# An eight-core block chain: x moves into the second MoE's PSUM sums, and the first LoRA LayerNorm reads PSUM

## The chip, the cores and the metric

The kernel runs on all 8 cores of one Trainium2 chip. Two cores work on each of the four batch entries: both compute the whole of the first four layers for it, and each its own half of the queries in the last two. Nothing is exchanged between cores. The metric is the device time in microseconds of the slowest core; the profile is of the core that was slowest in the profiled execution, core 6.

## The reference

For each of 4 batch entries there is x of 256 tokens by 256 channels, float32. Six residual steps follow one another:

```
x = x + 0.5 * MoE(layernorm(x))           # 16 experts of width 176, top 4 of 2 groups, and a shared expert of 352
x = x + RoPE_attention(layernorm(x))      # 16 heads, causal
x = x + 0.5 * MoE(layernorm(x))           # the same weights again
x = x + 0.5 * LoRA_MoE(layernorm(x))      # a base product, 8 experts of rank 16, top 2
x = x + landmark_attention(layernorm(x))
x = x + 0.5 * LoRA_MoE(layernorm(x))      # the same weights again

MoE(x): scores = sigmoid(x @ gate.T); keep the best 4 in the best 2 of 4 groups, weights scaled to sum 1
        y = sum over kept experts of weight * (silu(x @ W1.T) * (x @ W3.T)) @ W2.T
        z = (silu(x @ Ws1.T) * (x @ Ws3.T)) @ Ws2.T;   result y + z
```

## The kernel before

Tokens lie in two tiles of 128 (q = 0, 1), channels in two halves of 128 (k = 0, 1). Each engine has its program written out by hand, stage after stage, and waits on semaphores; there is no scheduler. TensorE runs all stages in one queue, and so does each other engine.

**The MoE stage.** The hidden width is cut into 25 chunks (CH) of 128 rows: chunks 0 to 2 are the shared expert, the others routed. For float32 accuracy in bfloat16, each weight and each activation is a high part and a low part, and each product is three (high by high, high by low, low by high). `up(c)` makes the two up projections of chunk c (12 products of 128x256, L530), ScalarE takes silu, VectorE multiplies and makes the low part `glo`, ScalarE the high part `ghi`, and `down(c)` (6 products, L582) adds the result into `psY`, two PSUM banks, which hold the sums of both token tiles over all chunks. `first_up` is chunk 0, written out by itself since x arrives in halves.

**Splitting weights in the first MoE.** The SyncE queue loads the chunks, 384 KB each, into ten staging slots. ScalarE makes the high part `w_hi` (L1391), GpSimd the low part `w_lo` in three pieces of 256 columns per chunk (L1377), except for two chunks: VectorE makes both parts of chunk 1 (L1408, L1412) and the low part of chunk 12. Semaphore `vector_split` counts VectorE's; TensorE's `up_high(1)` waits for its first count, which comes after the low part. In the first MoE, TensorE issues `up_high(c + 1)` ahead of `up_low(c)`; a slot is loaded again when its chunk is split. The weights stay in SBUF and the second MoE splits none.

**x in the first and in the second MoE.** In the first, two float32 products with twice the identity (`ident2`, L516) put 2x into `psY` ahead of all others, so that half the sums is the new x: the next LayerNorm reads `psY` directly with eps scaled by 4, and ScalarE copies x out meanwhile (`take_x`, L310). In the second, `psY` begins with down(0), ScalarE copies x from the projection's PSUM after the two `xT_hi` copies, and at the end VectorE makes x + 0.5 psY (L388, two instructions), after which the first LoRA LayerNorm reads x in SBUF.

**LayerNorm.** `ln_vector` on VectorE: statistics (L239, one per tile), aggregation (L242), then centring of tile 0, variance plus eps (L245), centring of tile 1 (both L255). GpSimd raises the variance to the power -1/2 (L273). TensorE fills the time with `keep_warm`, products of 128x512 whose result is dropped (L280): 11 before the second MoE, 10 before the first LoRA stage, and one (WARM_COPY) behind the transposes. Then it transposes the centred tiles (L296). In the second MoE the transposes are products with a diagonal of the roots (L293), so they also wait for GpSimd's power and for VectorE's `root_diagonal` (L331). ScalarE (`xT_hi`, L468; `take_xT`, L313) and VectorE (L337, L304) copy the transposed halves out, and the stage's first products follow (L530; L1323 in LoRA).

Of the kernel before, what the change touches and what calls it, by code (L numbers as in the profile page):

```python
# [27 lines left out]
NT = SEQ // P  # L28
# [94 lines left out]
def build(nc, x_in, gate_in, wall_in, wmisc_in, cf_in, cb_in, out):  # L123
    with ExitStack() as ctx:
# [87 lines left out]
        def is_split(eng, c, part=3):  # L212

            if c == BY_VECTOR:
                eng.wait_ge(vector_split, 1)
            elif c == LOW_BY_VECTOR:
                eng.wait_ge(vector_split, 2)
            else:
                eng.wait_ge(w_lo_done, 3 * (c - (c > BY_VECTOR) - (c > LOW_BY_VECTOR)) + part)
# [14 lines left out]
        def ln_vector(dve, S, src, ready, n=NT, order=range(NT), scale=1, normalise=True):  # L234
# [12 lines left out]
            if normalise:  # L247
                var_with_eps()
                root_ready(dve, S)
            for q in range(n):  # L250
                mean = mv[:, 2 * q:2 * q + 1]
                if normalise:
                    centred = nc.vector.tensor_scalar(tile(xn, q), src[q], mean, rstd[:, q:q + 1], ALU.subtract, ALU.mult)
                else:
                    centred = nc.vector.tensor_scalar(tile(xn, q), src[q], mean, None, ALU.subtract)  # L255
                centred.then_inc(S["xn"], 1)
                if q == 0 and not normalise:
                    var_with_eps()
# [23 lines left out]
        def ln_tensor(pe, S, psT, n=NT):  # L282
# [15 lines left out]
            if warm:  # L298
                keep_warm(WARM_COPY)
# [26 lines left out]
        def moe_vector(dve, S, src, ready, order=range(NT), split_high=lambda: None, split_low=lambda: None):  # L326
            ln_vector(dve, S, src, ready, order=order, normalise=S is moe[0])
# [55 lines left out]
            if S is moe[0]:  # L383
                return
# [71 lines left out]
        def moe_scalar(act, S, split):  # L456
# [12 lines left out]
            if S is moe[1]:  # L469
                take_x(act, S, NT, rope, [(tile(x, q), rope_core.psP[q]) for q in range(NT)])  # L470
# [36 lines left out]
        def moe_tensor(pe, S):  # L507
            lag = LAG[moe.index(S)]

            def add_x():  # L510

                for q in range(NT):
                    pe.wait_ge(ld_x[q], 16)
                pe.wait_ge(ident2_set, 1)
                for q in range(NT):
                    nc.tensor.matmul(psY[q], ident2, tile(x, q), start=True, stop=False, skip_group_check=True)  # L516
# [59 lines left out]
            def down(c):  # L576
# [3 lines left out]
                for q in range(NT):  # L580
                    for n, (g, w) in enumerate(((ghi_s, w_hi), (ghi_s, w_lo), (glo_s, w_hi))):
                        mm = nc.tensor.matmul(psY[q], tile(g[s], q, P), w[:, at],  # L582
                                              start=(S is moe[1] and c == n == 0),
# [6 lines left out]
            if S is moe[0]:  # L590
                add_x()
            first_up()
            for c in range(CH):
# [7 lines left out]
                if S is moe[1] and c == 2:  # L601
                    pe.wait_ge(rope["x_new"], NT)
# [656 lines left out]
        lora_psT, psL, psHid, psUp, psHW = bank[6:8], bank[0], bank[2], (bank[1], bank[3]), bank[4:6]  # L1259
        lw = w_("lora").rearrange("p (k n) -> p k n", k=KT)  # L1260

        def lora_vector(dve, S, src, ln_src, ready, n):
            ln_vector(dve, S, ln_src, ready, n, normalise=False)
            take_xT(nc.vector.tensor_copy, dve, S, lora_psT, 1, n)
# [33 lines left out]
            if n == 1:  # L1298
                dve.wait_ge(mark["x_new"], 1)
# [5 lines left out]
        def lora_scalar(act, S, n):  # L1305
            take_xT(act_copy, act, S, lora_psT, 0, n)
# [10 lines left out]
        def lora_tensor(pe, S, n):  # L1317
            ln_tensor(pe, S, lora_psT, n)
# [47 lines left out]
        def _(pool):  # L1366
# [3 lines left out]
            ln_pool(pool, moe[0])  # L1370
            for n, c in enumerate(c for c in range(CH) if c != BY_VECTOR):
# [3 lines left out]
                for m in range(3):  # L1375
                    at = slice(c * CW + m * D, c * CW + (m + 1) * D)
                    nc.gpsimd.tensor_tensor(w_lo[:, at], tile(w_stage[c % STAGES], m), w_hi[:, at],  # L1377
                                            ALU.subtract).then_inc(w_lo_done, 1)
# [24 lines left out]
        def _(dve):  # L1403
            at = slice(BY_VECTOR * CW, (BY_VECTOR + 1) * CW)

            def split_high():
                dve.wait_ge(ld_w[BY_VECTOR], 16)
                link.free(nc.vector.tensor_copy(w_hi[:, at], w_stage[BY_VECTOR]))  # L1408

            def split_low():  # L1410
                link.wait()
                nc.vector.tensor_tensor(w_lo[:, at], w_stage[BY_VECTOR], w_hi[:, at], ALU.subtract).then_inc(vector_split, 1)  # L1412
# [6 lines left out]
            lora_vector(dve, lora[0], x[:, :], [tile(x, q) for q in range(NT)], after(dve, moe[1]), NT)  # L1419
# [94 lines left out]
```

## Time and profile before

| | us |
|---|---|
| median of 3 runs | 204.26 (204.22 to 205.97) |
| the profiled execution's own time | 203.18 |
| its span on core 6, the slowest | 201.4 |
| spans of the 8 cores | 199.6 to 201.4 |
| TensorE busy | 182.6 (91%) |
| VectorE busy | 135.7 (67%) |
| ScalarE busy | 104.7 (52%) |
| GpSimd busy | 62.4 (31%) |

The stages on core 6, by the first statistics instruction of each LayerNorm: the first MoE to 62.9 us, RoPE attention to about 99, the second MoE to 154, the first LoRA stage to 164, landmark attention to 191.5, the second LoRA stage to the end. A span runs from the first to the last instruction of a core; the time of an execution is about 1.8 us longer than the slowest span. The median lies 1.08 us above the profiled execution. In a timeline row of several instructions (xN) the length is from the first start to the last end. A product of 128x256 is shown with some 0.27 us, since its passage through the array counts, but at full clock the next one starts 0.11 us after it.

### The profile page before, as it was taken

What the parts mean: (1) busy time and instruction counts of PE and PEld (TensorE: products, weight loads), DVE (VectorE), ACT (ScalarE), POOL (GpSimd) and SP (SyncE); (2) the same over time, 40 slices, a digit from 0 to 9 for tenths busy, and PEclk for the clock granted to TensorE, in tenths of its full rate; (3) what the DMA queues carried; (4) which work ended last, traced back from release to release, by engine and by line L of the source; (5) the groups of instructions that cost most, each with busy time, mean ns of one, the idle gap of its engine ahead of it and who ended that gap; (6) DMA issues with size and microseconds to landing.
All of it is one profiled execution on the core that took longest, in us unless ns stands there. A gap on an engine that the chain in (4) does not pass through costs nothing.

```text
span 201.4 us, 4246 instructions; the slowest of 8 cores (199.6 to 201.4 us)
## 1 busy us (share of the span) xinstructions
PE 182.6 (91%) x1601; PEld 139.9 (69%) x1601; DVE 135.7 (67%) x375; ACT 104.7 (52%) x245; POOL 62.4 (31%) x94
## 2 busy tenths in 40 slices
PE   7699899999999999898989999999999988898772
PEld 2368788888885455676568888888887746357640
DVE  2667878757577679996548468556466478888561
ACT  2377786776545177996336244433333104579320
POOL 0589999999941014000000000000000104700010
PEclk9979999999999999999999999999999999999998
DMA  5999968899000000000000000000000000000000
GB/s 103 282 293 334 352 219 225 240 262 308 7 0 3 0 0 2 3 0 3 0 5 0 3 0 0 3 0 0 5 0 0 3 0 0 0 3 0 3 0 28
DMA packets 4772, 13.54 MB, mean 67 GB/s; under 512 B 656, under 2 KB 1296, under 8 KB 4624
## 3 DMA queue, kind: packets, MB, share of 16 engines
q1 hardware_dynamic: 4752, 13.27, 22.3%
q8 instruction: 13, 0.21, 0.4%
q14 instruction: 7, 0.06, 0.1%
HBM read 13.14 MB, written 0.13 MB: 66 GB/s over the span
## 4 chain that ended last, share of the span: by engine, by line
PE 63%; DVE 19%; ACT 8%; issue 5%; DMA 3%; SPq 1%; POOL 0%; DVEq 0%; ACTq 0%
PE pp L530 31%; PE pp L582 15%; ACT scratch L756 3%; DMA scratch<-in_wall 3%; PE pp L280 3%; ACT scratch L765 2%; DVE scratch L722 2%; PE pp L1008 2%; DVE nmax L716 2%; PE pp L877 1%; DVE xn L255 1%; PE pp L822 1%; DVE stats L239 1%; PE pp L792 1%; PE pp L835 1%
## 5 line engine op out<-in xcount | busy, mean ns | idle before, releaser
L530 PE MATMUL pp<-xT_hi,w_hi 128*128 128x256 bf16 x200 | 51.3, 278 | 1.1 <-DVE w_lo L1412 0.5
L530 PE MATMUL pp<-xT_lo,w_hi 128*128 128x256 bf16 x200 | 51.0, 278 | 0.0
L1377 POOL TENSOR_TENSOR w_lo<-scratch,w_hi 128x256 bf16<-128x256 f32 x69 | 48.7, 742 | 2.8 <-ACT w_hi L1391 2.8
L530 PE MATMUL pp<-xT_hi,w_lo 128*128 128x256 bf16 x200 | 42.4, 274 | 0.4 <-POOL w_lo L1377 0.3
L273 POOL TENSOR_TENSOR lnt<-lnt 128x2 f32<-128x2 f32 (+1 forms) x6 | 4.1, 689 | 114.8 <-DVE lnt L245 114.8
L478 ACT ACTIVATE silu<-pp 128x256 f32<-128x256 f32 x50 | 18.9, 380 | 31.1 <-PE pp L530 31.1
L352 DVE TENSOR_TENSOR QKT<-silu,pp 128x256 f32<-128x256 f32 x44 | 18.4, 419 | 21.5 <-ACT silu L478 21.3
L582 PE MATMUL pp<-w_hi,ghi 128*128 128x256 bf16 x100 | 27.2, 272 | 0.9 <-DVE glo L364 0.9
L364 DVE TENSOR_TENSOR glo<-g,ghi 128x256 bf16<-128x256 f32 x50 | 26.4, 528 | 1.5 <-ACT ghi L487 1.2
L582 PE MATMUL pp<-w_hi,glo 128*128 128x256 bf16 x100 | 27.2, 272 | 0.0
L582 PE MATMUL pp<-w_lo,ghi 128*128 128x256 bf16 x100 | 27.2, 272 | 0.0
L487 ACT ACTIVATE ghi<-g 128x256 bf16<-128x256 f32 x50 | 20.6, 411 | 11.2 <-DVE g L357 8.6
L530 PEld LDWEIGHTS pp<-xT_hi,w_hi 128*128 128x128 bf16 x200 | 19.6, 99 | 4.8 <-ACT xT_hi L468 1.0
L1391 ACT ACTIVATE w_hi<-scratch 128x768 bf16<-128x768 f32 x24 | 19.9, 834 | 4.5 <-DMA scratch<-in_wall 4.5
L530 PEld LDWEIGHTS pp<-xT_hi,w_lo 128*128 128x128 bf16 x200 | 19.7, 99 | 3.3 <-POOL w_lo L1377 0.9
L530 PEld LDWEIGHTS pp<-xT_lo,w_hi 128*128 128x128 bf16 x200 | 19.9, 100 | 2.6
L357 DVE TENSOR_TENSOR g<-QKT,pp 128x256 f32<-128x256 f32 x44 | 18.2, 414 | 5.1 <-PE pp L606 5.1
L756 ACT ACTIVATE scratch<-pp,nmax 128x256 f32<-128x256 f32 (+1 forms) x48 | 17.5, 493 | 3.0 <-DVE nmax L716 3.0
L280 PE MATMUL pp<-w_hi 128*128 128x512 bf16 x71 | 18.1, 379 | 0.0
L716 DVE TENSOR_REDUCE nmax<-pp 128x4 f32<-128x1024 f32 (+1 forms) x12 | 12.4, 1039 | 2.8 <-PE pp L822 2.6
L835 PE MATMUL pp<-cf,scratch 128*128 128x128 f32 x80 | 12.0, 278 | 1.6 <-DVE scratch L722 1.5
L722 DVE TENSOR_TENSOR scratch<-pp,scratch 128x512 bf16<-128x512 f32 x20 | 13.0, 683 | 0.4 <-ACT scratch L765 0.2
(190 smaller groups left out, 283.8 us busy)
## 6 DMA issues: line engine op xcount, KB each, us to landing
scratch<-in_wall SPq DMA_DIRECT2D x25, 384.0 KB, 6.9
wm<-in_wmisc SPq DMA_DIRECT2D x1, 2312.0 KB, 14.1
cf<-in_const_f SPq DMA_DIRECT2D x1, 353.0 KB, 5.5
x<-in_x SPq DMA_DIRECT2D x2, 128.0 KB, 2.8
cb<-in_const_bf SPq DMA_DIRECT2D x1, 224.0 KB, 6.4
out<-x_own SPq DMA_DIRECT2D x1, 128.0 KB, 2.0
cf<-in_const_f SPq DMA_DIRECT2D x1, 72.0 KB, 3.3
gate<-in_gate SPq DMA_DIRECT2D x1, 16.0 KB, 4.9
```

The lines of the kernel that those rows point to most:

```text
L280: nc.tensor.matmul(ps, src[:, 0:P], src[:, P:P + 512], start=True, stop=True)
L352: nc.vector.tensor_tensor(u_s[n % (2 * SLOTS)], silu_s[n % SLOTS], h3(n), ALU.mult).then_inc(S["h_free"], 1)
L357: nc.vector.tensor_tensor(g_s[n % SLOTS], u_s[n % (2 * SLOTS)], psC, ALU.mult).then_inc(S["g"], 1)
L364: nc.vector.tensor_tensor(glo_s[s], g_s[n % SLOTS], ghi_s[s], ALU.subtract).then_inc(S["glo"], 1)
L478: nc.scalar.activation(silu_s[n % SLOTS], h1(n), ACT.Silu).then_inc(S["silu"], 1)
L487: nc.scalar.activation(ghi_s[n % G_SLOTS], g_s[n % SLOTS], ACT.Copy).then_inc(S["ghi"], 1)
L530: return nc.tensor.matmul((h1(c), h3(c))[m], w[:, at], xs[:, k * SEQ:(k + 1) * SEQ], start=first, stop=last, skip_group_check=(c == 0 or S ...
L582: mm = nc.tensor.matmul(psY[q], tile(g[s], q, P), w[:, at], start=(S is moe[1] and c == n == 0), stop=(c == CH - 1 and n == 2), skip_group ...
L722: nc.vector.tensor_tensor(PT_lo[m % 4], psPT[m % 3], PT_hi[m % 4], ALU.subtract).then_inc(S["PT_lo"], 1)
L756: e = nc.scalar.activation(Pr[q][:, (2 * a + c) * nk:(2 * a + c + 1) * nk], psS[q][:, a * 512 + c * nk:a * 512 + (c + 1) * nk], ACT.Exp, b ...
L1377: nc.gpsimd.tensor_tensor(w_lo[:, at], tile(w_stage[c % STAGES], m), w_hi[:, at], ALU.subtract).then_inc(w_lo_done, 1)
L1391: nc.scalar.activation(w_hi[:, c * CW:(c + 1) * CW], w_stage[c % STAGES], ACT.Copy).then_inc(w_hi_done, 1)
```

## The change

Four edits. In the second MoE, x is added by TensorE: `add_x` puts 2x into `psY` with two float32 identity products, tile 1 between the two halves of `first_up` and tile 0 ahead of `first_up`; for this ScalarE copies x ahead of `xT_hi`, each tile as soon as VectorE has centred it; the single warm product behind the transposes goes, and so does TensorE's wait for x at chunk 2. Its LayerNorm makes variance plus eps ahead of both centrings. VectorE's two closing instructions (L388) go, the first LoRA LayerNorm reads `psY` with eps scaled by 4, its transposes go to banks 4 and 5, and ScalarE copies x out of `psY`, halved, after its `xT` copy. In the first MoE, chunk 1 is shared: VectorE counts its high part by itself, which is what `up_high(1)` waits for, and makes the low part of the first 512 columns; GpSimd makes the last 256, right after chunk 0.

```diff
             if c == BY_VECTOR:
-                eng.wait_ge(vector_split, 1)
+                eng.wait_ge(vector_split, 2)
+                if part == 3:
+                    eng.wait_ge(w_lo_done, 4)
...
+            if root_first:
+                var_with_eps()
             for q in range(n):
...
-            if warm:
+            if warm and S is not moe[1]:
                 keep_warm(WARM_COPY)
...
-            dve.wait_ge(rope["x_new"], NT)
-            for q in range(NT):
-                dve.wait_ge(S["y"], q + 1)
-                nc.vector.scalar_tensor_tensor(tile(x, q), psY[q], 0.5, tile(x, q), ALU.mult, ALU.add).then_inc(S["x_new"], 1)
...
+            if S is moe[1]:
+                for q in range(NT):
+                    act.wait_ge(S["xn"], q + 1)
+                    nc.scalar.activation(tile(x, q), rope_core.psP[q], ACT.Copy).then_inc(rope["x_new"], 1)
             split(range(0, 1))
...
-            if S is moe[1]:
-                take_x(act, S, NT, rope, [(tile(x, q), rope_core.psP[q]) for q in range(NT)])
...
+                    if S is moe[1] and k == 0:
+                        add_x(range(1, NT))
                 logits()
...
-            if S is moe[0]:
-                add_x()
+            add_x(range(NT) if S is moe[0] else range(1))
             first_up()
...
-                if S is moe[1] and c == 2:
-                    pe.wait_ge(rope["x_new"], NT)
...
         def lora_scalar(act, S, n):
-            take_xT(act_copy, act, S, lora_psT, 0, n)
+            take_xT(act_copy, act, S, lora_psT[S], 0, n)
+            if S is lora[0]:
+                take_x(act, S, n, moe[1], [(tile(x, q), psY[q]) for q in range(NT)], 0.5)
...
                 for m in range(3):
...
+                    low(c, m)
+                if n == 0:
+                    pool.wait_ge(vector_split, 1)
+                    low(BY_VECTOR, 2)
...
-            lora_vector(dve, lora[0], x[:, :], [tile(x, q) for q in range(NT)], after(dve, moe[1]), NT)
+            lora_vector(dve, lora[0], x[:, :], psY, lambda k: dve.wait_ge(moe[1]["y"], k + 1), NT)
```

**TensorE at the head of the second MoE, before.** `x,ident` is the identity product, `w_hi` 128x512 the warm ones.

```order
L280 MATMUL pp<-w_hi 128x512 x11
L293 MATMUL pp<-root_diagonal,xn 128x128 x4
L280 MATMUL pp<-w_hi 128x512
L530 MATMUL pp<-xT_hi,w_hi 128x256 x2
L530 MATMUL pp<-xT_hi,w_lo 128x256 x2
L530 MATMUL pp<-xT_hi,w_hi 128x256 x2
L530 MATMUL pp<-xT_hi,w_lo 128x256 x2
L525 MATMUL pp<-gate,xTf 128x16 x4
```

And in the changed kernel:

```order
L284 MATMUL pp<-w_hi 128x512 x11
L297 MATMUL pp<-root_diagonal,xn 128x128 x4
L519 MATMUL pp<-x,ident 128x256
L533 MATMUL pp<-xT_hi,w_hi 128x256 x2
L533 MATMUL pp<-xT_hi,w_lo 128x256 x2
L519 MATMUL pp<-x,ident 128x256
L533 MATMUL pp<-xT_hi,w_hi 128x256 x2
L533 MATMUL pp<-xT_hi,w_lo 128x256 x2
L528 MATMUL pp<-gate,xTf 128x16 x4
```

One identity product takes the place of the single warm product, the other stands between the halves of chunk 0.

**VectorE from the end of the second MoE into the first LoRA stage, before.**

```order
L364 TENSOR_TENSOR glo<-g,ghi 128x256 x2
L388 SCALAR_TENSOR_TENSOR x<-pp,x 128x256 x2
L239 BN_STATS stats<-x 128x6 x2
L242 BN_AGGR mv<-stats 128x2 x2
L255 TENSOR_SCALAR xn<-x,mv 128x256
L245 TENSOR_SCALAR lnt<-mv 128x2
L255 TENSOR_SCALAR xn<-x,mv 128x256
```

And in the changed kernel:

```order
L368 TENSOR_TENSOR glo<-g,ghi 128x256 x2
L241 BN_STATS stats<-pp 128x6 x2
L244 BN_AGGR mv<-stats 128x2 x2
L259 TENSOR_SCALAR xn<-pp,mv 128x256
L247 TENSOR_SCALAR lnt<-mv 128x2
L259 TENSOR_SCALAR xn<-pp,mv 128x256
```

The two instructions that made x are gone, and the statistics and the centring read PSUM (pp) instead of x.

## Rows read from the trace of the kernel before

**Rows 1.** The page, section 1: busy us, share of span, number of instructions.

```profile
PE 182.6 (91%) x1601; PEld 139.9 (69%) x1601; DVE 135.7 (67%) x375; ACT 104.7 (52%) x245; POOL 62.4 (31%) x94
```

**Rows 2.** The list of cores: span, mean granted clock of TensorE.

```profile
core 0: 201.1 us, clock 0.987
...
core 6: 201.4 us, clock 0.988
core 7: 200.9 us, clock 0.994
```

**Rows 3.** Core 6 from 12 to 16 us: length, busy PE, PEld, DVE, ACT, POOL, PEclk, DMA, GB/s.

```profile
12.00:16.00 4.00, 4.00 (x22) 2.96 (x23) 2.04 (x13) 3.30 (x5) 4.00 (x7) 0.57 0.96 303
```

**Rows 4.** Timeline of core 6, first MoE: start, length, instruction, [idle before, releaser].

```profile
9.81 1.22 DVE L342 TENSOR_TENSOR xT_lo<-xTf,xT_hi 128x256 bf16<-128x256 f32 x2
10.90 0.60 PE L530 MATMUL pp<-xT_lo,w_hi 128*128 128x256 bf16 x4
11.38 46.50 POOL L1377 TENSOR_TENSOR w_lo<-scratch,w_hi 128x256 bf16<-128x256 f32 x66 [0.96 <-ACT w_hi L1391]
11.96 0.28 PE L530 MATMUL pp<-xT_hi,w_hi 128*128 128x256 bf16 x1 [0.46 <-DVE w_lo L1412]
16.02 0.39 ACT L478 ACTIVATE silu<-pp 128x256 f32<-128x256 f32 x1 [0.69 <-PE pp L530]
...
58.76 0.60 PE L530 MATMUL pp<-xT_hi,w_lo 128*128 128x256 bf16 x4
```

**Rows 5.** Timeline of core 7, same place, where GpSimd has no pause.

```profile
10.02 1.70 DVE L342 TENSOR_TENSOR xT_lo<-xTf,xT_hi 128x256 bf16<-128x256 f32 x2
11.77 0.39 PE L530 MATMUL pp<-xT_lo,w_hi 128*128 128x256 bf16 x2 [0.29 <-DVE xT_lo L342]
15.51 0.38 ACT L478 ACTIVATE silu<-pp 128x256 f32<-128x256 f32 x1 [0.47 <-PE pp L530]
```

**Rows 6.** Timeline of core 4, ScalarE, silu of chunk 1.

```profile
14.78 0.38 ACT L478 ACTIVATE silu<-pp 128x256 f32<-128x256 f32 x1
```

**Rows 7.** Timeline of core 6, head of the second MoE.

```profile
98.80 2.54 PE L280 MATMUL pp<-w_hi 128*128 128x512 bf16 x11
99.75 0.48 DVE L255 TENSOR_SCALAR xn<-pp,mv 128x256 f32<-128x256 f32 x1
100.16 0.16 DVE L245 TENSOR_SCALAR lnt<-mv 128x2 f32<-128x2 f32 x1
101.15 0.48 DVE L331 TENSOR_SCALAR root_diagonal<-cf,lnt 128x128 f32<-128x128 f32 x2 [0.45 <-POOL lnt L273]
101.58 1.13 PE L293 MATMUL pp<-root_diagonal,xn 128*128 128x128 f32 x8 [0.24 <-DVE root_diagonal L331]
102.30 0.38 ACT L468 ACTIVATE xT_hi<-pp 128x256 bf16<-128x256 f32 x1 [2.79 <-PE pp L293]
102.55 0.38 PE L280 MATMUL pp<-w_hi 128*128 128x512 bf16 x1
103.55 0.65 ACT L310 ACTIVATE x<-pp 128x256 f32<-128x256 f32 x2
103.71 0.39 PE L530 MATMUL pp<-xT_hi,w_hi 128*128 128x256 bf16 x2 [0.34 <-ACT xT_hi L468]
```

**Rows 8.** Chain of waits: float32 product x by identity in RoPE attention (two products).

```profile
94.72 0.96 PE pp L1038 x4
```

**Rows 9.** Timeline of core 6, second MoE's end and first LoRA stage.

```profile
153.82 0.76 DVE L388 SCALAR_TENSOR_TENSOR x<-pp,x 128x256 f32<-128x256 f32 x2 [1.59 <-PE pp L582]
153.87 2.32 PE L280 MATMUL pp<-w_hi 128*128 128x512 bf16 x10
155.89 0.35 DVE L255 TENSOR_SCALAR xn<-x,mv 128x256 f32<-128x256 f32 x1
156.03 0.81 PE L296 MATMUL pp<-cf,xn 128*128 128x128 f32 x4
...
158.86 0.61 ACT L1310 ACTIVATE lsmall<-pp,lsmall,lnt 128x8 f32<-128x8 f32 x2 [1.82 <-DVE lsmall L1275]
```

More of the change, by code:

```diff
@@ L232, in variances, with ln_vector @@
             return mv[:, :].rearrange("p (t k) -> p t k", k=2)[:, 0:n, 1]
-        def ln_vector(dve, S, src, ready, n=NT, order=range(NT), scale=1, normalise=True):
+        def ln_vector(dve, S, src, ready, n=NT, order=range(NT), scale=1, normalise=True, root_first=False):
             for k, q in enumerate(order[:n]):
@@ L256, in ln_vector @@
                 centred.then_inc(S["xn"], 1)
-                if q == 0 and not normalise:
+                if q == 0 and not (normalise or root_first):
                     var_with_eps()
@@ L326, in moe_vector @@
         def moe_vector(dve, S, src, ready, order=range(NT), split_high=lambda: None, split_low=lambda: None):
-            ln_vector(dve, S, src, ready, order=order, normalise=S is moe[0])
+            ln_vector(dve, S, src, ready, order=order, normalise=S is moe[0], root_first=S is moe[1])
             if S is moe[1]:
@@ L508, in moe_tensor, with add_x @@
             lag = LAG[moe.index(S)]
-            def add_x():
-                for q in range(NT):
-                    pe.wait_ge(ld_x[q], 16)
+            def add_x(tiles=range(NT)):
+                for q in tiles:
+                    if S is moe[0]:
+                        pe.wait_ge(ld_x[q], 16)
+                    else:
+                        pe.wait_ge(rope["x_new"], q + 1)
                 pe.wait_ge(ident2_set, 1)
-                for q in range(NT):
+                for q in tiles:
                     nc.tensor.matmul(psY[q], ident2, tile(x, q), start=True, stop=False, skip_group_check=True)
@@ L582, in down @@
                         mm = nc.tensor.matmul(psY[q], tile(g[s], q, P), w[:, at],
-                                              start=(S is moe[1] and c == n == 0),
+                                              start=False,
                                               stop=(c == CH - 1 and n == 2), skip_group_check=True)
@@ L1256, in mark_pool @@
             nc.gpsimd.tensor_tensor(x_own, x_own, own_a, ALU.add).then_inc(S["x_own"], 1)
-        lora_psT, psL, psHid, psUp, psHW = bank[6:8], bank[0], bank[2], (bank[1], bank[3]), bank[4:6]
+        lora_psT, psL, psHid, psUp, psHW = {lora[0]: bank[4:6], lora[1]: bank[6:8]}, bank[0], bank[2], (bank[1], bank[3]), bank[4:6]
         lw = w_("lora").rearrange("p (k n) -> p k n", k=KT)
         def lora_vector(dve, S, src, ln_src, ready, n):
-            ln_vector(dve, S, ln_src, ready, n, normalise=False)
-            take_xT(nc.vector.tensor_copy, dve, S, lora_psT, 1, n)
+            ln_vector(dve, S, ln_src, ready, n, scale=2 if S is lora[0] else 1, normalise=False)
+            take_xT(nc.vector.tensor_copy, dve, S, lora_psT[S], 1, n)
             root_ready(dve, S)
@@ L1297, in lora_vector @@
                                         tile(wn, q, LE).unsqueeze(2).broadcast_to([P, LE, LR]), ALU.mult).then_inc(S["hw"], 1)
-            if n == 1:
-                dve.wait_ge(mark["x_new"], 1)
+            dve.wait_ge(*((mark["x_new"], 1) if n == 1 else (moe[1]["x_new"], NT)))
             for q in range(n):
@@ L1370, in _, with low @@
             ln_pool(pool, moe[0])
+            def low(c, m):
+                at = slice(c * CW + m * D, c * CW + (m + 1) * D)
+                nc.gpsimd.tensor_tensor(w_lo[:, at], tile(w_stage[c % STAGES], m), w_hi[:, at],
+                                        ALU.subtract).then_inc(w_lo_done, 1)
             for n, c in enumerate(c for c in range(CH) if c != BY_VECTOR):
@@ L1403, in _ @@
         def _(dve):
-            at = slice(BY_VECTOR * CW, (BY_VECTOR + 1) * CW)
+            chunk = slice(BY_VECTOR * CW, (BY_VECTOR + 1) * CW)
+            up_part = slice(BY_VECTOR * CW, BY_VECTOR * CW + 2 * D)
             def split_high():
                 dve.wait_ge(ld_w[BY_VECTOR], 16)
-                link.free(nc.vector.tensor_copy(w_hi[:, at], w_stage[BY_VECTOR]))
+                nc.vector.tensor_copy(w_hi[:, chunk], w_stage[BY_VECTOR]).then_inc(vector_split, 1)
             def split_low():
-                link.wait()
-                nc.vector.tensor_tensor(w_lo[:, at], w_stage[BY_VECTOR], w_hi[:, at], ALU.subtract).then_inc(vector_split, 1)
+                dve.wait_ge(vector_split, 1)
+                nc.vector.tensor_tensor(w_lo[:, up_part], w_stage[BY_VECTOR][:, 0:2 * D], w_hi[:, up_part],
+                                        ALU.subtract).then_inc(vector_split, 1)
             nc.vector.memset(zeros, 0.0).then_inc(warm_up, 1)
```

11 lines of the change are left out of this document (3 added, 8 removed).

## The prediction, made before the changed kernel ran

> **What bounds the kernel now.** The page comes first: TensorE is busy 91% of the span and VectorE 67% [rows 1]. Inside an MoE nothing but TensorE's own queue matters, so an edit pays only at the joints, where TensorE's next useful product waits for another engine. The list of cores comes second, since the slowest core is the time: core 6 at 201.4 us, then core 0 at 201.1 and core 7 at 200.9 [rows 2]. Third come the timelines around the three places that the change touches: chunk 1 in the first MoE, the head of the second MoE, the start of the first LoRA stage. At each the reader should look for the row of TensorE with a releaser in brackets, and for warm products, which fill a wait and hide it, but also hold the queue until they are done.
>
> **Chunk 1 in the first MoE.** On core 6, up_high(1) starts at 11.96, released by the low part of chunk 1 [rows 4]. Its last predecessors are the four products that start at 10.90 and take 0.11 each, so TensorE could take it at 11.33: 0.63 us are lost. In the changed kernel it waits for the high part alone, which VectorE finished ahead of xT_lo. But GpSimd now works in the pause that it had before 11.38 [rows 4]: it was free at 11.38 - 0.96 = 10.42 and one piece takes 46.50 / 66 = 0.70, so it runs to 11.12, during VectorE's second xT_lo. On core 6 the two xT_lo take 1.22 together, the first beside GpSimd, the second in its pause: with 0.41 for the second, 0.81 for the first. On core 7, where GpSimd has no pause, they take 1.70, which is 0.85 each [rows 5]. So xT_lo ends at 10.62 + 0.85 = 11.47 instead of 11.03. On core 7 the products that wait for it start 0.05 behind its end and hold TensorE for two slots of 0.11: up_high(1) then starts at 11.47 + 0.05 + 0.22 = 11.74. The gain is 0.22 us. Bounds: +0.63 if xT_lo keeps its 0.41, and -0.1 if GpSimd's piece first waits for xT_lo (10.62) and holds VectorE for 0.70 before the second (11.32 + 0.41 + 0.27 = 12.0). I take 0.22, by core 7's row, the nearest case.
>
> The Trainium skill (SBUF — State Buffer, "Who interferes with whom") says that a VectorE instruction with two SBUF inputs and a GpSimd instruction that reads SBUF share a read port under an exclusive lock: whichever issues first holds it, the other blocks fully. By that rule the second xT_lo ends at 11.12 + 0.41 = 11.53, a gain of 0.16, or at the lower bound above. Core 7's 0.85 against 0.41 is what such a lock would leave.
>
> Is this on the path? silu of chunk 1 on ScalarE waited 0.69 us for TensorE on core 6 [rows 4] and 0.47 on core 7 [rows 5]; behind it stand ghi(0), glo(0), the routing and down(1). So gains up to 0.69 pass through. On core 4 there was no such wait [rows 6]: its gain is nothing, but core 4 is not the slowest. GpSimd's extra piece is free: it fits in the pause on core 6, and where there is none it moves the last w_lo from 11.38 + 46.50 = 57.88 to 58.58, still ahead of the products of chunk 24 at 58.76 [rows 4], of which the up ones need only the piece before. Those move earlier by the gain, which leaves no wait on core 6. SyncE's loads wait for the same splits as before, shifted by less than 0.2. VectorE's shorter low part (512 of 768 columns) ends in time that it idles anyway.
>
> **Head of the second MoE.** Variance moves ahead of the centring. The centring starts at 99.75, variance followed at 100.16, so GpSimd's power, root_diagonal and the transposes come 0.41 earlier: L293 from 101.58 to 101.17 [rows 7]. The 11 warm products allow it: 2.54 with a passage of 0.38 for the last is 10 steps of 0.216, so TensorE is free at 101.17. The transposes hold it 102.55 - 101.58 = 0.97, to 102.14. Then comes x of tile 0. ScalarE copies it after the centring (two copies take 0.65), near 100.7 for tile 0 and 101.1 for tile 1: TensorE doesn't wait. The price of one float32 identity product is 0.96 / 2 = 0.48 [rows 8]: TensorE is free at 102.62, xT_hi of half 0 is ready at 102.30 + 0.38 - 0.41 = 102.27, so nothing waits. Four products of 0.11 bring it to 103.05, x of tile 1 to 103.53; xT_hi of half 1 is ready at 103.71 - 0.41 = 103.30. Half 1 starts at 103.53 against 103.71: **0.18 us** gained. 0.41 earlier, with 0.96 added, is paid by the warm product that goes (0.22) and by idle time (0.51). Bounds: 0.41 if the identity products are hidden entirely, and 0 if they cost 0.57 each. From here TensorE bounds for 50 us, and it carries over. The dropped wait at chunk 2 cost nothing: x was copied by 103.55 + 0.65 = 104.20.
>
> **First LoRA stage.** The two instructions of L388 take 0.76 and go [rows 9]. Centring from PSUM takes 0.48 instead of 0.35 [rows 7, 9], so centring of tile 1 ends near 156.24 - 0.67 + 0.2 = 155.8. The expected 0.5 us do not arrive, though: the ten warm products hold TensorE until 153.87 + 2.32 - 0.38 + 0.22 = 156.03, and the transposes start at 156.03 already [rows 9]. What goes is the wait inside their row: four transposes take 0.81, since that of tile 1 waits for the centring that ends at 156.24. Without it three steps of 0.11 and one passage of 0.27 are 0.60. Gain **0.21 us**; bounds 0 (the row's length is something else) and 0.67 (warm products do not hold). ScalarE's two copies of x cost 0.65 in an idle time of 1.82 before the exponentials [rows 7, 9]: hidden, with over 1 us left even if the rest comes 0.2 earlier.
>
> **Sum.** 0.22 + 0.18 + 0.21 = 0.61 us on core 6, of the profiled 203.18: 202.57. The median shown is 204.26, 1.08 higher, which this profile doesn't explain; the same gain on it gives **203.6 us**.
>
> **Rivals.**
> - *The start gives nothing* (+0.39 us gain only): GpSimd's piece takes the place of the wait, by the lower bound above, or another core without the wait becomes the slowest. For it: the cores differ by DMA arrival, and core 4's ScalarE didn't wait. Against: cores 6, 0 and 7 are the slow ones. 203.9 us. The rule on the lock stands on this side. Chance 0.22.
> - *Slower: TensorE loses its clock in the second MoE.* On core 6 the granted clock over 12 to 16 us is 0.57 [rows 3], that is mostly the lower level of 1.2 GHz, after the idle time before 11.96. It lost 4 x 0.43 = 1.7 us of TensorE's time, but only 0.69 reached ScalarE. The same fall behind the head of the second MoE, where the warm product is gone, meets a TensorE that is the bound: +1.7 - 0.61 gives 205.3 us. It decides once the clock row of any 4 us there shows under 0.65 on the slowest core. Against: the idle time there shrinks, and it was at 1.0 with more. Chance 0.10.
> - *The fall at 12 us goes away*: TensorE has a shorter gap before it. All of core 6's 0.69 comes back: 0.69 + 0.39 = 1.08, 203.2 us. Against: core 7 had a longer gap and no fall, so gap and fall aren't tied. Chance 0.13.
> - *The warm products do not bind* in LoRA, and the removed 0.67 comes back whole: 0.22 + 0.18 + 0.67, 203.2 us. Chance 0.05.
>
> The forecast, all three terms within their bounds, has the remaining 0.50. All cases but one are a gain, and all lie within 1% (2.04 us, about what a measurement of this kernel can tell from no change). The best sum of bounds, 0.63 + 0.41 + 0.67 = 1.71, gives 202.6; the other end takes a part of the clock case and the spread of the runs shown (up to 205.97): 204.9. Range 202.6 to 204.9. Faster by over 1%: 0.06, needing all best bounds and some luck of the runs; within 1%: 0.89; slower by over 1%: 0.05, the clock case on a bad run.
>
> **What would show it.** (1) up_high(1) on cores 6 and 0 released by xT_lo or by nothing, xT_lo at 0.8 or more beside GpSimd, silu of chunk 1 earlier. (2) First transposes of the second MoE 2.37 us behind the start of the 11 warm products instead of 2.78 (101.58 - 98.80), identity products of 0.48 each, half 1 with no wait for xT_hi. (3) The LoRA transposes in one row of 0.60, right behind the warm products, though centring was done before. It would be wrong if the transposes wait for ScalarE, if the copies of x delay xT_hi, or if the LoRA stage gains over 0.4 us.

## The result, and the profile after

| | before | changed |
|---|---|---|
| median us (17 executions each) | 204.05 (202.73 to 205.97) | 202.87 (201.94 to 204.08) |
| ratio to before, 95% interval | | 0.9951 (0.9931 to 0.9970) |

The changed kernel is 0.5% faster, about 1.0 us by the ratio. The forecast was 203.6 us, within 1%, range 202.6 to 204.9. Comparisons leave out executions in which the cores of one die ran markedly longer at a lower clock. The profiled execution took 202.72 us. Its page, against [rows 1], shows two instructions less on VectorE and two more on ScalarE, and its list of cores, against [rows 2], another slowest core:

```profile
PE 182.4 (91%) x1597; PEld 140.5 (70%) x1604; DVE 135.2 (67%) x373; ACT 105.4 (52%) x247; POOL 63.3 (32%) x95
```

```profile
core 4: 200.8 us, clock 0.988
```

**Head of the second MoE**, timeline of the changed kernel, core 4 (start, length, instruction, [idle before, releaser]), to be laid beside [rows 7]:

```profile
99.16 0.43 DVE L241 BATCH_NORM_STATS2 stats<-pp 128x6 f32<-128x256 f32 x1 [0.84 <-PE pp L879]
...
99.91 0.17 DVE L247 TENSOR_SCALAR lnt<-mv 128x2 f32<-128x2 f32 x1
...
100.50 0.78 ACT L464 ACTIVATE x<-pp 128x256 f32<-128x256 f32 x2 [0.83 <-DVE xn L259]
100.92 0.48 DVE L335 TENSOR_SCALAR root_diagonal<-cf,lnt 128x128 f32<-128x128 f32 x2
...
101.35 1.13 PE L297 MATMUL pp<-root_diagonal,xn 128*128 128x128 f32 x8
...
102.31 0.60 PE L519 MATMUL pp<-x,ident 128*128 128x256 f32 x2
...
102.75 0.38 PE L533 MATMUL pp<-xT_hi,w_hi 128*128 128x256 bf16 x2
...
103.18 0.60 PE L519 MATMUL pp<-x,ident 128*128 128x256 f32 x2
...
103.62 0.38 PE L533 MATMUL pp<-xT_hi,w_hi 128*128 128x256 bf16 x2
```

Variance stands ahead of both centrings, and `root_diagonal` starts 1.76 us behind the last statistics (99.16) instead of 2.15. ScalarE has x before the transposes end. An identity product (its row of two records is one float32 product) holds TensorE from 102.31 to 102.75, 0.44 us, and the second from 103.18 to 103.62. Half 1 starts 4.46 us behind the statistics; before, 4.71 (99.00 to 103.71; 4.70 on the mean of the cores), so the head gains 0.24.

**First LoRA stage**, same core, beside [rows 9]:

```profile
153.99 2.10 PE L284 MATMUL pp<-w_hi 128*128 128x512 bf16 x9
...
155.20 0.48 DVE L259 TENSOR_SCALAR xn<-pp,mv 128x256 f32<-128x256 f32 x1
...
155.93 0.60 PE L300 MATMUL pp<-cf,xn 128*128 128x128 f32 x4
...
156.63 0.65 ACT L314 ACTIVATE x<-pp 128x256 f32<-128x256 f32 x2
...
157.05 3.78 PE L1326 MATMUL pp<-wm,xTf 128*128 128x8 f32 x24 [0.30 <-DVE xTf L308]
...
158.55 0.61 ACT L1313 ACTIVATE lsmall<-pp,lsmall,lnt 128x8 f32<-128x8 f32 x2 [1.26 <-DVE lsmall L1277]
...
162.23 1.13 PE L1343 MATMUL pp<-wm,hwT 128*128 128x256 f32 x4 [0.17 <-ACT hwT L1318]
...
163.04 0.88 DVE L1303 SCALAR_TENSOR_TENSOR x<-pp,lnt,x 128x256 f32<-128x256 f32 x2 [1.37 <-PE pp L1343]
```

(x9: the record of the first of the ten warm products is missing.) The transposes follow the warm products in one row of 0.60 us. Centring was done at 155.20 + 0.48 = 155.68, and TensorE came 0.25 later. ScalarE's copies of x lie in its idle time, of which 1.26 us are left.

**The stages in numbers.** Between the same instructions (last statistics ahead of the second MoE, VectorE's first instruction behind its sums, first statistics of landmark attention) the cores agree within 0.02 us in the second MoE and in the LoRA stage, in this and every later kernel, so there a difference of 0.03 can be read from one profiled execution. In RoPE attention they agree within 0.05 us but for the cores whose clock fell (last section; core 4 here took 37.59), and its column gives the median:

| us, 8 cores | RoPE attention | second MoE | first LoRA stage |
|---|---|---|---|
| before | 36.11 | 54.82 | 10.29 |
| changed | 36.12 | 54.49 | 10.19 |

Together 0.43 us; the forecast for both joints was 0.39. Of the 0.33 in the second MoE, 0.24 lie at its head. Another 0.08 lie at its end, at the border itself. The last product before, core 6 (L388 follows at 153.82 [rows 9]), and the border in the changed kernel, core 4:

```profile
153.76 0.27 PE L582 MATMUL pp<-w_hi,glo 128*128 128x256 bf16 x1
```

```profile
153.65 0.76 DVE L241 BATCH_NORM_STATS2 stats<-pp 128x6 f32<-128x256 f32 x2 [1.51 <-PE pp L587]
153.67 0.27 PE L587 MATMUL pp<-w_hi,glo 128*128 128x256 bf16 x1
```

L388 starts 0.06 us behind the start of the last product, the statistics 0.02 ahead of it (they begin with tile 0, whose sum is complete by then). L388 stood behind two waits, for x and for the sum, the statistics stand behind one; that this is the 0.08 is argued, not tested. Counted this way, the head gives 0.24, the LoRA joint 0.17 and the 50 us between them 0.01. That leaves 0.6 us of the measured 1.0, and the question whether the start pays for it.

### The profile page after: what moved, and what is told of

It is laid out like the page before. It is cut to its first block, busy times and chain, and to the rows that moved or that the text cites. A ratio compares the mean times of both kernels' runs of the same rounds, so it can differ in the third digit from the quotient of the medians.

```text
span 200.8 us, 4248 instructions; the slowest of 8 cores (199.3 to 200.8 us)
## 1 busy us (share of the span) xinstructions
PE 182.4 (91%) x1597; PEld 140.5 (70%) x1604; DVE 135.2 (67%) x373; ACT 105.4 (52%) x247; POOL 63.3 (32%) x95
## 4 chain that ended last, share of the span: by engine, by line
PE 64%; DVE 17%; ACT 9%; DMA 4%; issue 3%; SPq 1%; DVEq 0%; ACTq 0%
PE pp L533 29%; PE pp L587 15%; DMA scratch<-in_wall 4%; PE pp L284 4%; ACT scratch L758 3%; ACT scratch L767 2%; DVE scratch L724 2%; PE pp L879 2%; PE pp L1010 2%; DVE nmax L718 2%; PE pp L824 1%; PE pp L794 1%; DVE xn L259 1%; DVE stats L241 1%; PE pp L837 1%
## 5 line engine op out<-in xcount | busy, mean ns | idle before, releaser
L533 PE MATMUL pp<-xT_hi,w_hi 128*128 128x256 bf16 x200 | 49.9, 273 | 1.6 <-ACT xT_hi L470 0.9
L1376 POOL TENSOR_TENSOR w_lo<-scratch,w_hi 128x256 bf16<-128x256 f32 x70 | 49.6, 746 | 3.3 <-ACT w_hi L1400 3.3
L533 PE MATMUL pp<-xT_lo,w_hi 128*128 128x256 bf16 x200 | 49.6, 273 | 0.3 <-DVE xT_lo L346 0.3
L284 PE MATMUL pp<-w_hi 128*128 128x512 bf16 x63 | 16.4, 379 | 0.5 <-issue 0.2
```

Of the source, the lines that this page charges most:

```text
L284: nc.tensor.matmul(ps, src[:, 0:P], src[:, P:P + 512], start=True, stop=True)
L533: return nc.tensor.matmul((h1(c), h3(c))[m], w[:, at], xs[:, k * SEQ:(k + 1) * SEQ], start=first, stop=last, skip_group_check=(c == 0 or S ...
```

## The experiments

Eight kernels (1 to 4 and 5 to 8) are timed against the kernel before, each set of four on one chip; three more (9 to 11) have one profiled execution each. Medians move by tenths with the clock of single cores (last section), so I use two steadier measures beside the ratio: the stages above, and the mean span over 8 cores and the executions compared. That mean is 201.29 us (plus or minus 0.08, the standard error) for the kernel before in the first set and 201.20 (0.08) in the second. The lower quartile of the same spans, 200.50 us in both sets (standard error of a difference about 0.1), hardly sees the cores whose clock fell.

**1 and 2: the start alone, and all but the start.** The first is the kernel before with only chunk 1's sharing:

```diff
-                link.free(nc.vector.tensor_copy(w_hi[:, at], w_stage[BY_VECTOR]))
+                nc.vector.tensor_copy(w_hi[:, chunk], w_stage[BY_VECTOR]).then_inc(vector_split, 1)
...
+                if n == 0:
+                    pool.wait_ge(vector_split, 1)
+                    low(BY_VECTOR, 2)
```

> The kernel before with the sharing of chunk 1 alone; everything in the second MoE and in LoRA as before. Theory A: the joints of the second MoE and of LoRA give 0.42 us of the 1.0 measured (0.26 and 0.16 by the two traces), and the rest, 0.2 to 0.9 us, comes from chunk 1. Then this kernel is 0.2 to 0.9 us faster than before, and from the last statistics ahead of the second MoE to the first of the landmark stage it takes 65.10 us, as before. Theory B: the start gives nothing, cores differ by DMA arrival, and the rest of the 1.0 is the measurement: time within 0.2 us of before. In both, up_high(1) is no longer released by VectorE's low part.

The second is the changed kernel with these lines taken back.

> The changed kernel with chunk 1 back as before (VectorE makes all of it, counted once after the low part). Theory A: 0.42 us faster than before and 0.2 to 0.9 slower than the changed kernel. Theory B: as fast as the changed kernel within the interval. Both: 64.68 us from the last statistics ahead of the second MoE to the landmark stage's, since that part is the changed kernel's.

Measured: 1 gave a ratio of 0.9970 (0.9941 to 1.0000), 2 gave 0.9962 (0.9926 to 0.9999). The mean spans fell by 0.30 us (0.10) and by 0.84 us (0.14), the lower quartiles by 0.0 and by 0.8. The stages of 1 are those of before (54.82 and 10.28), those of 2 are those of the changed kernel. The ratio of 1 decides between neither theory; its spans speak for B: the 0.30 comes from fewer long ones (11% of them over 202 us against 27%), and the lower quartile has not moved. So the gain stands nearly whole without the start, and what the joints give, 0.43, is half of it.

**3: fewer warm products in the LoRA stage**, since they, not the centring, hold TensorE there:

```diff
-WARM_LN = {1: 6, 2: 11, 3: 10, 4: 10, 5: 4}
+WARM_LN = {1: 6, 2: 11, 3: 7, 4: 10, 5: 4}
```

> The changed kernel with 7 warm products instead of 10 ahead of the first LoRA transposes. Theory A (the warm products hold the queue): the centring of tile 0 is done 0.9 us before they end, so three fewer let the transposes start 0.5 us earlier, at the end of the first centring, and the stage gets 0.35 to 0.45 us shorter; the transposes' row grows to about 1.0 us with the wait for tile 1 back in it. Rival: something else holds the transposes (their weights, the semaphore): the stage keeps its length. Second rival: TensorE's granted clock falls in the longer idle time, and the time grows by 1 us or more.

Measured: 203.46 us, ratio 0.9918 (0.9881 to 0.9955); the LoRA stage is 9.93 us on every core, 0.26 under 10.19 and less than the 0.35 to 0.45 of theory A. The warm products did bind: the transposes start 1.64 us behind the first statistics instead of 2.29. Of these 0.65, 0.38 come back as a wait within the transposes' row, here on core 6, 0.99 us instead of 0.60:

```profile
153.82 0.99 PE L300 MATMUL pp<-cf,xn 128*128 128x128 f32 x4
```

**4: variance first, alone**, in the kernel before:

```diff
+            if root_first:
+                var_with_eps()
...
-            ln_vector(dve, S, src, ready, order=order, normalise=S is moe[0])
+            ln_vector(dve, S, src, ready, order=order, normalise=S is moe[0], root_first=S is moe[1])
```

> The kernel before with variance plus eps ahead of both centrings in the second MoE, and nothing else. Theory A: transposes 0.40 us earlier, and without identity products all of it arrives: 0.41 us less between the statistics and the first product of half 1, against 0.26 in the changed kernel, where 0.15 pays for the identity products. Rival: the 11 warm products hold the queue, as in LoRA, and less than 0.2 arrives.

Measured: ratio 0.9984 (0.9945 to 1.0023), second MoE 54.43 us, 0.39 under before, of 0.41 expected. Timeline of core 4 of this kernel:

```profile
99.84 1.13 PE L295 MATMUL pp<-root_diagonal,xn 128*128 128x128 f32 x8
...
101.97 0.39 PE L532 MATMUL pp<-xT_hi,w_hi 128*128 128x256 bf16 x2 [0.34 <-ACT xT_hi L470]
```

Half 1 starts 4.32 us behind the last statistics (at 97.65). The changed kernel, with the identity products, needs 4.46.

**5: the changed kernel again, and 6: the order alone.** Kernel 6 is the kernel before, with chunk 1's high part counted by itself and no piece for GpSimd.

> The changed kernel once more, on the same chip as the others of this call. The stage of the second MoE should again be 54.49 us and the LoRA stage 10.19 on every core (54.82 and 10.29 in the kernel before): 0.43 us together. Theory A (the three places give all there is): the ratio is 0.9970 or a little under, that is 0.43 plus at most 0.2 from the start. Theory B (the whole of the 1.0 us seen in the result is from the change): 0.995 again. If B, the part above 0.43 must lie in the first MoE, since the stages behind it were equal to 0.01 us.

> The kernel before, and of the change only this: VectorE counts chunk 1's high part by itself, and TensorE's up_high(1) waits for that. VectorE still makes the whole low part, GpSimd keeps its pause. Theory A (the order is what pays, GpSimd's piece beside xT_lo is its price): the second xT_lo keeps its 0.41 us on the cores where GpSimd pauses, up_high(1) follows the products of xT_lo without a wait, 0.3 to 0.6 us earlier than before against the first of chunk 0's products; the ratio 0.997 or better. Theory B (GpSimd's share is needed, since VectorE's longer low part delays what stands behind it): gated products of chunk 0 on VectorE start later than with the share, and nothing is gained over before. Second MoE 54.82 and LoRA 10.29 in both.

Measured: 5 gave 203.61 us, ratio 0.9969 (0.9932 to 1.0006), mean span 0.71 us (0.12) under before, lower quartile 0.7: more than the 0.43 of theory A, less than the 1.0 of theory B. 6 gave 0.9975 (0.9939 to 1.0010), mean span 0.04 us (0.12) under before, lower quartile 0.1 above it. The timelines tell why. First the changed kernel, core 1:

```profile
9.65 1.70 DVE L346 TENSOR_TENSOR xT_lo<-xTf,xT_hi 128x256 bf16<-128x256 f32 x2
...
10.85 0.84 ACT L1400 ACTIVATE w_hi<-scratch 128x768 bf16<-128x768 f32 x1 [2.27 <-DMA scratch<-in_wall]
...
11.41 0.39 PE L533 MATMUL pp<-xT_lo,w_hi 128*128 128x256 bf16 x2 [0.29 <-DVE xT_lo L346]
11.64 0.27 PE L533 MATMUL pp<-xT_hi,w_hi 128*128 128x256 bf16 x1
...
13.35 1.28 ACT L474 ACT_TABLE_LOAD   x1
...
14.64 0.38 ACT L478 ACTIVATE silu<-pp 128x256 f32<-128x256 f32 x1
...
15.65 0.38 ACT L478 ACTIVATE silu<-pp 128x256 f32<-128x256 f32 x1
...
15.81 0.28 PE L533 MATMUL pp<-xT_hi,w_hi 128*128 128x256 bf16 x1 [0.52 <-ACT w_hi L1400]
20.34 0.27 PE L587 MATMUL pp<-w_hi,ghi 128*128 128x256 bf16 x1 [0.70 <-DVE glo L368]
```

And kernel 6, core 6:

```profile
9.32 1.22 DVE L342 TENSOR_TENSOR xT_lo<-xTf,xT_hi 128x256 bf16<-128x256 f32 x2
...
10.85 0.27 PE L530 MATMUL pp<-xT_hi,w_hi 128*128 128x256 bf16 x1
...
15.56 0.28 PE L530 MATMUL pp<-xT_hi,w_hi 128*128 128x256 bf16 x1 [1.03 <-ACT w_hi L1391]
20.09 0.27 PE L582 MATMUL pp<-w_hi,ghi 128*128 128x256 bf16 x1 [0.71 <-DVE glo L364]
```

From the start of `xT_lo` to up_high(1) it takes 2.15 us before (11.96 - 9.81 in [rows 4]), 1.98 where GpSimd shares (here from 9.65 to 11.64 as the rows round it), and 1.53 with the order alone (9.32 to 10.85); these are also the commonest values over all cores (23 of 32, 35 of 56, 9 of 16). GpSimd's piece makes the pair of `xT_lo` take 1.70 us instead of 1.22, so the second 0.89 instead of 0.41, and eats most of the gain.

But neither gain arrives. ScalarE splits the weights of chunks 2 and 3 from 10.85 and 12.40, each released by a DMA, then makes the scores, loads a table for 1.28 us, and silu of chunk 0 starts at 14.64. Silu of chunk 1 follows 1.01 us later without a wait, and TensorE waits for ScalarE's next high part (0.52 us; 1.03 in kernel 6) and for `glo` ahead of down(0) (0.70; 0.71 in kernel 6). The wait for `glo` of 0.70 stands in the kernel before too: on its core 4 it ends 10.24 us behind the start of `xT_lo`, here 10.69 and in kernel 6 10.77 (20.34 - 9.65 and 20.09 - 9.32). There TensorE is released by the chain through ScalarE and VectorE, and what it wins at 11.6 only lengthens its waits ahead of that release: that for ScalarE's high part stands on core 1 and not on core 4 before.

A wait of over 0.2 us of ScalarE for TensorE at silu of chunk 1, as on cores 6 and 7 in [rows 4, 5], stood on 5 of 32 cores over the four kernels with the old start and on 4 of 56 over the seven with the shared one: the profile before, with 3 of 8, happened to be rich in them. On all but core 7 of the kernel before, the granted clock from 12 to 16 us was then below 0.75. The first MoE ends, by the first statistics behind it, at 62.07 us (standard error 0.12) on the mean of those 32 cores, at 62.10 (0.07) on the mean of the 56, and at 61.97 (0.08) over the 16 of the two with the order alone (6 and 8): no difference clear of its error.

**7 and 8: fewer warm products, a wait moved, and the order alone.** Both have seven warm products and

```diff
+            if n == NT:
+                dve.wait_ge(moe[1]["x_new"], NT)
             dve.wait_ge(S["hidden"], 1)
```

in place of the same wait ahead of L1303; kernel 8 has also the start of kernel 6.

> The changed kernel with seven warm products instead of ten ahead of the first LoRA stage, and VectorE's wait for ScalarE's copy of x set ahead of its wait for the hidden products, where it has time. Theory A (the extra wait costs the 0.05 to 0.07 us that the LoRA stage lost at its end): the stage is 9.93 - 0.06 = 9.87 us. Theory B (what was lost there is not the wait but the longer way of TensorE's last products): it stays at 9.93. Second MoE 54.49 in both; the time 0.3 under that of the changed kernel.

> As the kernel before this one, and chunk 1 not shared: VectorE makes its whole low part, the high part counted first, as in the kernel with the order alone. It is the candidate for the fastest. Theory A: the start is as good or better than with the share, so the time is that of the kernel before this one or up to 0.3 under it. Theory B: the share is worth something, 0.1 to 0.3 over it.

Measured: 7 gave 203.42 us, ratio 0.9942 (0.9906 to 0.9977); 8 gave 203.28 us, ratio 0.9948 (0.9911 to 0.9985). The LoRA stage is 9.90 us in both, between the two theories for 7. VectorE starts its last pair 0.74 us behind L1343's products instead of 0.81 (163.04 - 162.23 above):

```profile
160.96 1.13 PE L1346 MATMUL pp<-wm,hwT 128*128 128x256 f32 x4 [0.17 <-ACT hwT L1321]
161.70 0.92 DVE L1306 SCALAR_TENSOR_TENSOR x<-pp,lnt,x 128x256 f32<-128x256 f32 x2 [1.29 <-PE pp L1346]
```

but the pair then takes 0.92 instead of 0.88, so 0.03 of the 0.07 arrives. Mean spans are 0.88 us (0.12) and 1.22 us (0.12) under before, 0.17 and 0.51 under kernel 5, where the stages give 0.29 for both. Kernels 3, 7 and 8 are the fastest. The ratios don't tell 7 and 8 apart; the mean spans do, by 0.34 us (0.12) in favour of the order alone, a little more than theory A's 0.3. Kernel 6 against the kernel before shows no such gain of the order alone, so whether the start is worth something there, or the clock made the difference, stays open.

**Where the other half comes from.** Landmark attention and the last LoRA stage take the same before and after (27.45 and 7.43 us on cores whose clock did not fall). Past them nothing differs but the store of the result, and that is where it is. It takes 2.33 to 2.62 us from its issue to the end of SyncE's last instruction in the kernel before (mean over the cores 2.44) and 2.05 to 2.26 in the changed one (2.10): 0.34 us. The view of the DMA engines, core 4, in 40 slices of the 1.8 us that follow the issue: GB/s, DMA queues, and the issue with its median us to landing. Before:

```profile
GB/s 0 0 0 0 0 0 0 0 0 0 0 0 182 0 0 0 0 0 46 250 273 341 341 341 364 341 228 160 91 46 23 23 23 23 0 0 0 0 0 0
...
q14 instruction: 1, 0.01, 1.6%
...
out<-x_own SPq DMA_DIRECT2D x1, 128.0 KB, 2.0
```

and changed:

```profile
GB/s 0 0 0 0 0 0 0 0 0 0 0 0 0 0 0 0 0 0 23 182 341 364 364 364 341 364 251 205 91 23 0 0 0 0 0 0 0 0 0 0
...
out<-x_own SPq DMA_DIRECT2D x1, 128.0 KB, 1.7
```

Before, a read of instructions (q14, 8 KB) starts in slice 12, 0.54 us behind the issue, shortly ahead of the store's own packets, and the store has a tail of 23 GB/s at its end. The changed kernel has no such read there and no tail; it has one 3.2 to 3.4 us behind the issue, past the end of the core. That goes for every profiled core: over the 48 of the six kernels with 375 instructions on VectorE the last packet ends 1.51 to 1.85 us behind the issue, over the 56 of the seven with 373, 1.36 to 1.41.

**9 and 10: whose read is it?** Kernel 9 is the kernel before with the doubled identity written three times at the start, 10 the changed kernel with a memset in the second MoE's routing made three times:

```diff
+                for n in range(2):
+                    nc.scalar.activation(ident2, ident, ACT.Copy, scale=2.0).then_inc(ident2_set, 1)
+                    act.wait_ge(ident2_set, n + 1)
...
-                pe.wait_ge(ident2_set, 1)
+                pe.wait_ge(ident2_set, 3)
```

```diff
+            for _ in range(2 if S is moe[1] else 0):
+                link(nc.vector.memset(ties[:, :, 0:E], 0.0))
```

> The kernel before with two more instructions on ScalarE: the doubled identity is written three times at the start, where ScalarE waits for weights. ScalarE then has as many instructions as in the changed kernel. In the traces so far the last store (x_own to out) takes 2.0 to 2.3 us from issue to landing in the kernel before and in the ones with the start or the variance alone, and a read of 8 KB of instructions lies 0.5 us behind its issue; in the changed kernel and all that have its second MoE the read lies 0.4 us ahead of the issue and the store takes 1.7 us on most cores. Theory A (the number of ScalarE's instructions sets when that read comes): the read moves ahead of the issue and most cores show 1.7 us. Theory B (another queue's number does): 0.5 us behind it and 2.0 us, as before. Stages otherwise as before: 54.82 and 10.29 us.

> The changed kernel with two more instructions on VectorE: a memset of the routing is made three times in the second MoE, so that VectorE has again as many instructions as before the change. Theory A (VectorE's number sets when the last read of instructions comes): the read falls behind the issue of the last store again, by 0.5 us, and the store takes 2.0 us or more on all cores. Theory B (another queue's number does): the read stays 0.4 us ahead, the store at 1.7 us on most cores. The second MoE 54.49 us, up to 0.1 more if the routing there is late.

Measured, the page and then the same view of core 4, kernel 9:

```profile
PE 182.9 (90%) x1601; PEld 139.7 (69%) x1601; DVE 136.7 (67%) x375; ACT 105.3 (52%) x247; POOL 62.9 (31%) x94
```

```profile
GB/s 0 0 0 0 0 0 0 0 0 0 0 0 182 0 0 0 0 0 23 159 341 364 319 341 364 319 273 228 91 23 23 0 23 23 0 0 0 0 0 0
...
q14 instruction: 1, 0.01, 1.8%
...
out<-x_own SPq DMA_DIRECT2D x1, 128.0 KB, 2.0
```

Kernel 10:

```profile
PE 183.5 (91%) x1604; PEld 140.7 (69%) x1604; DVE 135.3 (67%) x375; ACT 105.3 (52%) x247; POOL 63.0 (31%) x95
```

```profile
GB/s 0 0 0 0 0 0 0 0 0 0 0 0 182 0 0 0 0 0 23 182 319 296 341 341 341 387 273 205 91 23 23 0 0 23 0 23 23 0 0 0
...
q14 instruction: 1, 0.01, 1.9%
...
out<-x_own SPq DMA_DIRECT2D x1, 128.0 KB, 2.2
```

Two instructions more on ScalarE bring a read about 0.3 us ahead of the issue on most cores, where the changed kernel has one, and do nothing for the store: the read behind the issue is still there, and the landing takes 2.0 to 2.3 us. Two more on VectorE bring the read behind the issue back on all eight cores, with a landing of 2.0 to 2.3. So there are two reads. ScalarE's is harmless; VectorE's is the one that holds the store, and it stands there with 375 instructions on VectorE and not with 373. The store then takes 2.43 us by the same measure, 0.33 more than in the changed kernel. That fits the reads past the core's end: the kernels with 245 or 373 have one 3.2 to 3.9 us behind the issue, kernels 9 and 10, with both counts at their higher value, none. The recorded sentence that the read had moved ahead was wrong: one had come and another had moved behind the end. The stages are untouched (54.82 and 10.29; 54.49 and 10.19), as expected.

**11: the identity products uncovered.**

```diff
-                    if S is moe[1] and k == 0:
-                        add_x(range(1, NT))
...
-            add_x(range(NT) if S is moe[0] else range(1))
+            if S is moe[0]:
+                add_x()
             first_up()
+            if S is moe[1]:
+                add_x()
```

> The changed kernel with both identity products behind the whole of chunk 0's up products instead of ahead of either half, so that no wait covers them. They cost 0.44 us each. Theory A (in the changed kernel the waits for xT_hi would cover them in part): half 0 starts at the end of its xT_hi, about 0.3 us earlier than with a product ahead of it, half 1 at the end of its own, 0.3 to 0.5 us earlier, then 0.88 us of products follow uncovered: the stage of the second MoE is 54.49 + 0.4 to 0.55 = 54.9 to 55.05 us, longer than in the kernel before (54.82). Theory B (TensorE does not wait for xT_hi there, the products cost the same wherever they stand): 54.49. The LoRA stage stays at 10.19.

Measured: 55.22 us, 0.73 over the changed kernel and 0.40 over before. Theory A holds in its direction, and the price of 0.4 to 0.55 was too low. Timeline of core 4 (last statistics at 98.16):

```profile
101.51 0.39 PE L533 MATMUL pp<-xT_hi,w_hi 128*128 128x256 bf16 x2
...
102.47 0.39 PE L533 MATMUL pp<-xT_hi,w_hi 128*128 128x256 bf16 x2 [0.35 <-ACT xT_hi L470]
...
104.16 1.03 PE L519 MATMUL pp<-x,ident 128*128 128x256 f32 x4
105.03 0.27 PE L533 MATMUL pp<-xT_hi,w_hi 128*128 128x256 bf16 x1
```

The two products cost 105.03 - 104.16 = 0.87 us. Half 1 waits again for `xT_hi`, 0.35 us, and starts 4.31 us behind the statistics, only 0.15 earlier than in the changed kernel and not the 0.3 to 0.5 expected: ScalarE idles 0.58 us ahead of that `xT_hi`, released by VectorE's copy `xTf`. So of 0.87 us, 0.15 are on the path where the change put them and 0.72 are covered.

## Why the prediction was right, and where it was not

The time, 202.87 us, lay in the range, though near its lower end and 0.7 under the 203.6 forecast, and within 1% of before, which had the highest chance. The two joints came near their terms and by their mechanisms. That the total did not fall short of 0.61 us was luck: a term of 0.22 did not come, and 0.34 came from a place that no term named.

- **Start, 0.22: nothing.** The mechanics were as said: the second `xT_lo` slower beside GpSimd, up_high(1) released early, 0.17 gained there (2.15 to 1.98). The prediction took half of core 7's pair, 0.85 us, for the second `xT_lo`; the first takes 0.81 of it, so the second takes 0.89. The Trainium skill's rule on the shared port (SBUF — State Buffer, "Who interferes with whom") gave 0.16, and the trace agrees on the gain. The step that failed is "Is this on the path?": there the prediction read ScalarE's wait for TensorE from cores 6 and 7 of one execution and took the slow cores for typical. Kernel 6, with 0.62 at that place, shows the same nothing (0.04, plus or minus 0.12). The rival that said so, "the start gives nothing", had 0.22 and the right mechanism for this part, another engine's wait taking the place. Kernel 1 shows 0.30 (0.10) in its mean span but 0.0 in its lower quartile: the difference lies among the long spans, and no run shows whether the edit or the clock made it. What sets kernel 8 apart from 7 stays open.
- **Head, 0.18: 0.24.** Variance first gave 0.39 alone (0.41 forecast). The identity products cost 0.44 each and not 0.48, the price taken from RoPE attention [rows 8], whose row of 0.96 holds the passage of the last product too; 0.15 of both is exposed, and 0.39 less 0.15 is 0.24. TensorE waited for neither ScalarE's copies nor half 1.
- **LoRA, 0.21: 0.17.** To the first products behind the transposes, 0.21 it is: they start 3.28 us behind the first warm product, 3.49 before. At the end 0.04 was given back, nearly all by VectorE's wait for ScalarE's copy of x, set right ahead of an instruction that another engine already holds back: kernel 7, with the wait moved, gets 0.03 back. The prediction counted the copy, not the wait.
- **Left out: the store, 0.34.** No term was about it, since no line of the change touches it. The joints' 0.43 and this make 0.77; the mean spans say 0.71 (0.12) for kernel 5 and 0.84 (0.14) for kernel 2, the lower quartiles 0.7 and 0.8. The first comparison's 1.0 lies above, within its interval (0.6 to 1.4).
- **Slower rival, 205.3:** the clock in the second MoE did not fall on any core (54.49 on all eight). **The fall at 12 us goes away** (203.2): it did not. The granted clock from 12 to 16 us is below 0.75 on 5 of 32 cores with the old start and on 10 of 56 with the shared one, core 6 of the changed kernel among them (0.70). **The warm products do not bind:** kernel 3 shows that they do.

## What to carry to other kernels

A wait in one profiled execution says what can bind, not how often: before costing an edit at a place that hangs on DMA arrivals, count the cores that show the wait, and follow TensorE past the edit to its next wait for the same chain. Work put on the bound engine costs only what sticks out of the waits beside it (0.15 of 0.87 us here), so where it stands matters more than what it costs; and a warm-up sized for the old wait must shrink with it (0.26 us here). When stages account for half of a change, look behind the last instruction.

## What the runs showed of the hardware

- **Instruction reads share the DMA engines.** VectorE's read of 8 KB, 0.52 to 0.86 us behind the issue of the last store, makes the core end 0.34 us later on the mean (kernel before against changed; 0.31 over all 48 and 56 cores), and whether it falls there hangs on the count of VectorE's instructions over the whole program: 375 or 373. That the read is VectorE's is inferred from kernels 9 and 10, each profiled in one execution on 8 cores; the trace names no engine for it. At which other counts it falls there, no run shows.
- **The clock falls on some cores, neither in the second MoE nor in the first LoRA stage.** In RoPE attention 15 of 104 profiled cores took 37.6 to 37.8 us instead of 36.1, in landmark attention 10 took 28.5 to 28.7 instead of 27.45, eight of these on neighbours (cores 2 and 3, 4 and 5, and 0 to 3 of one execution). From 12 to 16 us, in the first MoE, 16 had a granted clock below 0.75. The changed kernel's core 4 fell in RoPE attention, beside core 5. Stretches of 90 to 99 us: length, busy PE, PEld, DVE, ACT, POOL, granted clock, DMA, GB/s:

```profile
90.00:99.00 9.00, 7.60 (x72) 5.57 (x71) 3.84 (x9) 3.92 (x12) 0.00 (x0) 0.81 0.00 0
...
90.00:99.00 9.00, 7.57 (x83) 5.41 (x80) 4.99 (x14) 4.85 (x13) 0.05 (x1) 1.00 0.00 0
```

  0.81 against 1.00: between the levels of 1.2 and 2.4 GHz, so at the lower one for part of the stretch: from 94 to 97 us core 4 stands at 0.50 and core 5 at 1.00. Ahead of that, from 90 to 93 us, TensorE was busy for 2.02 us on core 4 and for 2.23 on core 5, both at 1.00. Such a core ends 1.0 to 1.7 us late, as much as any of the edits was worth, and as the slowest core it is the time. What makes one core fall and its neighbour, with the same program, not, the runs don't show.
